# Where GpSimd issues three of four pairs of expert weight loads in a fused SSM and mixture-of-experts layer

### Which function is being tuned?

```python
h = layernorm(x)
xc = silu(depthwise_conv4(h) + conv_b)             # along the sequence
delta = softplus(xc @ Wd.T + bd)                   # (b, l, 256)
B, C = xc @ Wb.T, xc @ Wc.T                        # 16 states each
A = -exp(log_a)                                    # (256, 16)
for t in range(l):                                 # the state-space recurrence
    s = exp(A * delta_t) * s + delta_t * xc_t * B_t
    y_t = (s * C_t).sum(over 16 states)
x = x + (y * sigmoid(h @ Wg.T + bg)) @ Wo.T + bo
h2 = layernorm(x)
scores = sigmoid(h2 @ gate_w.T)                    # 8 experts, top 2 of scores + bias
routed = sum over the 2 experts e of down_e(square(relu(up_e(h2 * score_e))))   # bf16, hidden 352
x = x + routed + down_s(square(relu(up_s(h2))))    # shared expert, float32
```

### What does the change do?

Pair 0 is still issued as soon as the last batch of x has landed; the call is only moved into the table. Pairs 1, 2 and 3, which were issued ahead of units 0, 1 and 8, are issued ahead of units 50, 54 and 58, which are the own units of states 2, 6 and 10.

```diff
     "pool": {
-        0: [("experts", 0, 1), ("u", 0, 0)],
-        1: [("experts", 0, 2), ("u", 0, 1)],
-        8: [("experts", 0, 3), ("u", 1, 0)],
+        0: [("experts", 0, 0), ("u", 0, 0)],
+        1: [("u", 0, 1)],
+        8: [("u", 1, 0)],
         11: [("u", 1, 1)],
         12: [("u", 2, 0)],
         16: [("u", 2, 1)],
         35: [("u", 3, 0)],
         37: [("u", 3, 1), ("rest", 3, 0)],
         41: [("rest", 3, 1)],
+        50: [("experts", 0, 1)],
+        54: [("experts", 0, 2)],
+        58: [("experts", 0, 3)],
     },
...
             pool.wait_ge(x_loaded[-1], 16)
-            load_experts(0)
             made = 0
```

### Where does the old version spend its time?

The page is one execution under the profiler, slowest core; times in us unless marked ns, Lnnn a source line. Parts: engine busy times, 40 slices in busy tenths (PEclk is TensorE's granted clock), DMA queues, the critical chain, the costliest instruction groups (busy, mean ns, idle before and its releaser), DMA issues.

```text
span 252.9 us, 3402 instructions; the slowest of 8 cores (249.0 to 252.9 us)
## 1 busy us (share of the span) xinstructions
PE 209.8 (83%) x1139; PEld 137.8 (54%) x1149; DVE 192.8 (76%) x348; ACT 149.3 (59%) x229; POOL 100.6 (40%) x70
## 2 busy tenths in 40 slices
PE   8588555797879559999989989487897999899994
PEld 3233122354627258457789857256685765456563
DVE  3773629959896955999978999999999766254673
ACT  2544678799839077999899993472702033253452
POOL 1130520638302129509999984978252000000000
PEclk9959959689979998999999999979999999999999
DMA  5879394055400056233363221040000000000002
GB/s 135 283 93 137 66 200 97 10 124 80 97 0 4 10 154 252 94 89 138 104 167 101 84 86 41 0 114 13 0 3 0 0 0 3 1 0 0 4 0 83
DMA packets 8257, 18.11 MB, mean 72 GB/s; under 512 B 1072, under 2 KB 3632, under 8 KB 8112
## 3 DMA queue, kind: packets, MB, share of 16 engines
q1 hardware_dynamic: 6656, 14.47, 19.1%
q0 software_dynamic: 1152, 3.15, 8.2%
q10 hardware_dynamic: 432, 0.29, 0.5%
HBM read 20.26 MB, written 0.79 MB: 83 GB/s over the span
## 4 chain that ended last, share of the span: by engine, by line
PE 47%; DVE 21%; issue 13%; POOL 9%; ACT 4%; DMA 3%; DVEq 0%; SPq 0%; POOLq 0%; ACTq 0%
PE banks L1395 8%; POOL ring L636 7%; PE banks L1315 6%; PE banks L1325 5%; DVE xin L1118 5%; PE banks L1563 4%; PE banks L1555 4%; PE banks L1421 4%; PE banks L1428 3%; DVE xn L1131 3%; PE banks L1273 3%; PE banks L1517 2%; DVE ring L1107 2%; DVE ring L1104 2%; DMA xin<-x 2%
## 5 line engine op out<-in xcount | busy, mean ns | idle before, releaser
L1395 PE MATMUL banks<-diag,uT 128*128 128x128 f32 x464 | 57.1, 280 | 7.1 <-ACT diag L830 2.9
L1395 PEld LDWEIGHTS banks<-diag,uT 128*128 128x128 f32 x464 | 55.0, 195 | 11.9 <-issue 7.3
L1107 DVE SCALAR_TENSOR_TENSOR ring<-banks,ring 128x1024 f32<-128x1024 f32 x32 | 38.0, 1219 | 6.1 <-PE banks L1395 4.7
L636 POOL TENSOR_TENSOR ring<-u,Bb 128x1024 f32<-128x1024 f32 x12 | 28.1, 2365 | 17.3 <-DMA Bb<-bc_far 17.3
L1428 PE MATMUL banks<-still 128*128 128x512 bf16 x98 | 28.7, 421 | 1.4 <-DVE still L912 1.1
L854 ACT ACTIVATE banks<-delta_own,negA 128x512 f32<-128x512 f32 x20 | 13.0, 680 | 23.2 <-DVE xin L1118 23.2
L1104 DVE SCALAR_TENSOR_TENSOR ring<-banks,ring 128x512 f32<-128x512 f32 x32 | 20.6, 684 | 7.2 <-PE banks L1395 4.6
L639 POOL TENSOR_TENSOR ring<-u_own,Bb 128x1024 f32<-128x1024 f32 x10 | 23.5, 2362 | 2.5 <-issue 1.3
L1118 DVE TENSOR_TENSOR_SCAN xin<-banks,h_first,ring 128x512 f32<-128x512 f32 x20 | 24.3, 1265 | 0.0
L603 POOL TENSOR_TENSOR u<-delta,xc 128x512 f32<-128x512 f32 x6 | 8.7, 1445 | 29.9 <-DVE delta L975 29.9
L1325 PE MATMUL banks<-xc,wf 128*128 128x512 f32 x32 | 19.1, 725 | 0.0
(11 more groups left out here) (166 smaller groups left out, 351.9 us busy)
## 6 DMA issues: line engine op xcount, KB each, us to landing
Bb<-bc_far SPq DMA_DIRECT2D x8, 512.0 KB, 4.2
Bb<-bc_own SPq DMA_DIRECT2D x4, 512.0 KB, 3.7
wuT<-w_up POOLq DMA_DIRECT2D x4, 384.0 KB, 7.4
wdT<-w_down POOLq DMA_DIRECT2D x4, 384.0 KB, 9.8
Bb<-bc_near SPq DMA_DIRECT2D x3, 512.0 KB, 6.9
xpT<-w_tail SPq DMA_DIRECT2D x1, 1032.0 KB, 6.9
xin<-x SPq DMA_DIRECT2D x2, 512.0 KB, 8.9
Cb<-bc_own SPq DMA_DIRECT2D x4, 256.0 KB, 5.6
```

What stands on the lines that cost most here:

```text
L636: g.tensor_tensor(sum_in_sbuf(q), u[:, h, a:b], row, ALU.mult).then_inc(input_pool, 1)
L1107: last = v.scalar_tensor_tensor(out=drop, in0=keep, scalar=1.0, in1=drop, op0=ALU.mult, op1=ALU.mult, accum_out=acc[:, 1, h, n:n + 1])
L1395: last = t.matmul(sum_in_psum(q)[:, col:col + P], uT[:, a // P + k, i * P:(i + 1) * P], diag[:, d % DIAGS, k * P:(k + 1) * P], start=True, ...
```

### How long did it take before?

| | before |
|---|---|
| median of 3 runs | 254.32 us (254.24 to 254.67) |
| profiled execution, own time | 254.67 us |
| its span, slowest core | 252.9 us (cores 249.0 to 252.9) |
| TensorE busy | 209.8 us, 83% |
| VectorE (DVE) busy | 192.8 us, 76% |
| ScalarE (ACT) busy | 149.3 us, 59% |
| GpSimd (POOL) busy | 100.6 us, 40% |
| chain that ended last | PE 47%, DVE 21%, issue 13%, POOL 9%, ACT 4%, DMA 3% |

### What was expected?

The prediction took POOL as not limiting near the start and VectorE's scans as setting the pace in the own stage. With 0 removed and 0 added it gave 254.3 us, 8 in 10 between 253.6 and 255.2 us.

### Faster or slower?

Run time stayed within half a per cent, up by 0.4%.

The changed kernel took 255.65 us (median of 20 runs, 253.33 to 257.17); beside it the kernel before took 254.59 us (20 runs, 253.36 to 255.66). The ratio is 1.004, with a 95% interval of 1.0021 to 1.006: slower by about 1 us. Ratios and their intervals are taken from runs in the chip's usual, faster state alone, so they need not be the quotient of two medians. The profiled execution took 255.34 us, with a span of 253.6 us on core 2.

A forecast was written before the change was run, and what follows sets the result against it.

The forecast's parts named there:

- the own stage has room: Where the loads arrive: POOL's inputs stay ahead of VectorE's scans; state 7 has 3.0 us slack against 1.15 us of issues.
- the case that the forecast named as the strongest for a slower kernel: Own stage: eight cores fetch experts at once, a row needs 12 us, scans stall some 2 us; about 256.2 us, slower 0.24.
- State 10, which the forecast called tighter: Own stage: with a row landing of 8.6 us, its product ends at 177.9 us, 1.3 us ahead of its scan.
- a gain from lighter traffic near the start: Near the start: earlier, less crowded near rows move TensorE's start, faster by some 0.7 us; chance of faster 0.18.
- POOL is not what the kernel waits for: Near the start, where the loads leave: removing issues of 1.15 us a pair from POOL takes 0 from the chain.
- 0 added: Whole chain: the moved loads lengthen it by nothing, neither near the start nor in the own stage.

### Why was the prediction wrong?

**The main cause.** The changed kernel was slower by 1.06 us (255.65 against 254.59 us) because a VectorE scan near 29 us, on the chain that ended last, took 2.37 us instead of 1.27. The scan makes the second half of R, the running sum of delta. Now it runs beside a product on POOL, u = delta times xc, second half, which used to be held back 1.15 us by the issues of a load of expert weights. The proof is in two runs. With every load left where it was and only the order of that load and that product turned, the scan took 2.37 us too and the time was 256.88 us against 254.57. With all three loads moved and POOL made to wait for the scan, the scan took 1.27 us and the time was 254.43 us.

**Right: the own stage has room.** The forecast was that POOL's inputs stay ahead of VectorE's scans in spite of three times 1.15 us of issues. VectorE's own stage took 51.8 to 52.2 us on every core before and after, and the case that the forecast named as the strongest for a slower kernel, scans that stall there, did not come. In the changed kernel the tightest input was that of state 7: ready 2.0 us ahead of its scan on the slowest core (3.0 us before), and 1.8 us at the least on any core. State 10, which the forecast called tighter, was ready at 173.3 us, 5.7 us ahead of its scan at 179.03. The forecast had its product start at 175.5 us, with the longest landing of all for its row; it started at 170.94, since the row landed in 4.2 us. The landing of 9.5 us was that of the last row, which is needed only at 183.99 us. The 9.8 us that the forecast read as the most that expert loads need is the median of four; the longest took 13.0 us, before and after.

**Not shown: a gain from lighter traffic near the start.** The forecast gave it a small chance. The near rows of B did land sooner, in a median of 4.0 to 4.4 us on the eight cores of the changed kernel, against 4.2 to 9.3 us before and 4.0 to 5.8 us in the run with all loads left near the start and one order turned. On one core of eight of the kernel before, VectorE's first near input waited 1.71 us for such a row, and in the changed kernel none did; but none did in the run with the order turned either. With the collision removed, 254.43 against 254.57 us is within the interval.

**Wrong: "POOL is not what the kernel waits for" near the start, so taking an issue away from it removes nothing and adds nothing.** This step failed. The sum looked at the product that the load held back only as data: made by 32.9 us, used at 38.9 us. That it comes 1.15 us earlier is indeed of no use to what reads it. But while a product runs on POOL, VectorE's scan of R has to wait, and the earlier place is on top of that scan. The term "0 added" measures 1.10 us: from VectorE's first delta to its first near input 12.58 us instead of 11.48. Averaged over the eight cores of each profile, the stretch from the first delta to the own stage was 119.7 us in three profiles with the collision (119.6 to 120.0) and 119.0 us in three without it (118.6 to 119.2), a difference of 0.8 us; the timed medians differ by 0.9 to 1.1 us for the change.

**The trace of before had it.** Two equal products on POOL took 2.30 and 1.29 us; the long one ran beside the first scan of R. And the last scan of R, at 83.28 us, took 2.38 us beside a product on POOL, where the others on this core took 1.27 or 1.28. Equal work with two durations on one engine is how such a collision looks, and both engines were at the same place in time. The Trainium skill, SBUF — State Buffer, section "SBUF: two separate sides", states that VectorE and GpSimd share a pair of ports under an exclusive lock, that a VectorE operation with two SBUF inputs contends with a GpSimd operation that reads SBUF, and that whichever starts first keeps it for the whole instruction. This case's traces agree that one runs undisturbed and the other ends about 1.1 us behind it: scan 1.28 us and product 2.30, or product 1.26 us and scan 2.37. Which of the two had started first they don't settle. In the recorded starts the scan is ahead every time, by 0.05 us where it ran undisturbed and by 0.02 to 0.04 us where it had to wait.

### What carries over to other kernels?

Before work is taken off an engine that is "not the bottleneck", ask what the next instruction of that engine will now run beside. An issue, a wait or a short idle time can be what keeps two engines apart; if so, make the order explicit, as a wait of 1.37 us on POOL did here: the time was that of the kernel before (254.43 against 254.57 us), with three loads moved. A list of durations of equal instructions, grouped by what the other engine did at the time, shows this before any change.

### What did the runs show of the hardware?

- A POOL product of 128x512 float32 with both inputs in SBUF and a VectorE scan with delta and R in SBUF don't run side by side: one of them keeps its time and the other takes 1.0 or 1.1 us more (1.27 to 2.37 us for the scan, 1.29 to 2.30 us for the product), in six profiles and on all their cores.
- Issues of DMA on POOL did not collide with the same scan: before, 0.60 and 0.55 us of issues (at 30.46 us) beside a scan that took 1.27 us.
- In the own stage each of VectorE's scans has one of its inputs in PSUM (banks), and these took 2.45 us for two both beside POOL's products and without them: those at 164.92 us in the changed kernel lie within 4.67 us of products on POOL (from 164.20 us), and those at 179.03 are beside an idle POOL.
